# Five rows instead of seven in the ring of gathered rows, and half of the next unit's weights loaded and split one unit early

### Which function is being tuned?

```python
def _rgcn(x, edge_index, edge_type, weight, root, bias):
    src, dst = (edge_index[0], edge_index[1])
    msgs = x[src]
    out = x @ root + bias
    for r in range(8):
        mask = (edge_type == r).astype(x.dtype)
        sums = jax.ops.segment_sum(msgs * mask[:, None], dst, num_segments=n)
        cnt = jax.ops.segment_sum(mask, dst, num_segments=n)
        mean = sums / jnp.maximum(cnt, 1.0)[:, None]
        out = out + mean @ weight[r]
    return out
u = _rgcn(x, edge_index, edge_type, weight, root, bias)
z = jnp.concatenate([u, x], axis=1) @ w_gate + b_gate
h = jnp.tanh(u) * z + x * (1.0 - z)
```

### Which lines change?

The ring of gathered rows has five places (the four of `room` and one of `os`). The two places in `xn` become `unit_first`, into which the first four weight pieces of the next unit are loaded as soon as the current unit's first four pieces are split. The other four pieces are loaded over wl's second half in one DMA. The last row tile of each unit takes its pieces in the order 4 to 7, 0 to 3. ScalarE copies pieces 0 to 3 to wh after the second last slot of the old unit, and pieces 4 to 7 after the second slot of the new unit; VectorE subtracts in the same two groups, after steps 0 and 2 of the four slots at the unit's end. In the first row tile of units 1 to 3 the two slots come after pieces 1 and 3, not after 5 and 7.

```diff
-RING1 = 7
+RING1 = 5
@@ slot_steps
     if m == 0:
-        return 5, 7
+        return (1, 3) if j else (5, 7)
@@
-        y_at = [("room", i * D) for i in range(4)] + [("xn", D), ("xn", 0), ("os", 0)]
+        y_at = [("room", i * D) for i in range(4)] + [("os", 0)]
+        unit_first = place("unit_first", "xn", [P, 4, HALF])
@@ SyncE
+            def unit_begins(j, src):
+                if j == 1:
+                    for done in relation_stores():
+                        sp.wait_ge(*done)
+                else:
+                    sp.wait_ge(wl_ready, 8 * (SPLIT_ROOT + j - 1) + 4 + 1)
+                sp.dma_start(unit_first[:], wide(src[0:4 * P, :])).then_inc(unit_in[0], 16)
+
+            def unit_ends(j, src):
+                sp.wait_ge(w_free, W_FREE_ROOT + 7 * j - 3)
+                sp.dma_start(unit_raw[:, 4:8, :], wide(src[4 * P:8 * P, :])).then_inc(unit_in[1], 16)
+
             def next_unit(j, src):
-                sp.wait_ge(w_free, W_FREE_ROOT + 7 * j - 3)
-                sp.dma_start(unit_raw[:, 0:4, :], wide(src[0:4 * P, :])).then_inc(unit_in[0], 16)
-                sp.wait_ge(w_free, W_FREE_ROOT + 7 * j - 1)
-                sp.dma_start(unit_raw[:, 4:6, :], wide(src[4 * P:6 * P, :])).then_inc(unit_in[1], 16)
-                sp.wait_ge(v_full, V_ROOT + j * NT)
-                sp.dma_start(unit_raw[:, 6:8, :], wide(src[6 * P:8 * P, :])).then_inc(unit_last_in, 16)
+                unit_begins(j, src)
+                unit_ends(j, src)
@@ TensorE
-                    for k in range(KD):
+                    order = [4, 5, 6, 7, 0, 1, 2, 3] if m == NT - 1 else list(range(KD))
+                    for n, k in enumerate(order):
...
-                        if k in slot_steps(j, m):
-                            sum_slot(slots_before(j, m) + slot_steps(j, m).index(k))
+                        if n in slot_steps(j, m):
+                            sum_slot(slots_before(j, m) + slot_steps(j, m).index(n))
@@ ScalarE
-                if s + 1 in UNIT_END:
-                    j = UNIT_END.index(s + 1) + 1
-                    for k in range(KD):
-                        if k in (0, 4):
-                            act.wait_ge(unit_in[k // 4], 16 * j)
-                        if k == 6:
-                            act.wait_ge(unit_last_in, UNIT_LAST + 16 * j)
+                if s + 2 in UNIT_END:
+                    j = UNIT_END.index(s + 2) + 1
+                    act.wait_ge(unit_in[0], 16 * j)
+                    for k in range(4):
+                        if k < 3:
+                            act.wait_ge(w_free, W_FREE_ROOT + 7 * j - 7 + 4 + k + 1)
+                        else:
+                            act.wait_ge(v_full, V_ROOT + j * NT)
+                        copy(wh[:, k, :], unit_first[:, k, :]).then_inc(wh_ready, 1)
+                if s - 1 in UNIT_END:
+                    j = UNIT_END.index(s - 1) + 1
+                    act.wait_ge(unit_in[1], 16 * j)
+                    for k in range(4, KD):
                         copy(wh[:, k, :], unit_raw[:, k, :]).then_inc(wh_ready, 1)
@@ VectorE
-                    if i == CHANGE - AHEAD - 1 and j < 3:
-                        for k in range(KD):
+                    if j < 3 and i in (0, 2):
+                        for k in range(2 * i, 2 * i + 4):
+                            part = unit_first if k < 4 else unit_raw
                             dve.wait_ge(wh_ready, 8 * (SPLIT_ROOT + j + 1) + (k + 1))
-                            v.tensor_tensor(wl[:, k, :], unit_raw[:, k, :], wh[:, k, :].bitcast(F32), ALU.subtract).then_inc(wl_ready, 1)
+                            v.tensor_tensor(wl[:, k, :], part[:, k, :], wh[:, k, :].bitcast(F32), ALU.subtract).then_inc(wl_ready, 1)
```

More of the change, by code:

```diff
@@ L1383, in _ @@
                         pe.wait_ge(gate0_kept, G_KEPT + (j - 2) * NT + m - 1)
-                    for k in range(KD):
+                    order = [4, 5, 6, 7, 0, 1, 2, 3] if m == NT - 1 else list(range(KD))
+                    for n, k in enumerate(order):
                         if m == 0:
                             pe.wait_ge(wl_ready, 8 * (SPLIT_ROOT + j) + (k + 2))
-                        mm(o, xh[:, m, k, :], wh[:, k, :], start=(k == 0), stop=False)
+                        mm(o, xh[:, m, k, :], wh[:, k, :], start=(n == 0), stop=False)
                         mm(o, xl[:, m, k, :], wh[:, k, :], start=False, stop=False)
-                        last = mm(o, xh[:, m, k, :], wl[:, k, :], start=False, stop=(k == KD - 1))
-                        if k == KD - 1:
+                        last = mm(o, xh[:, m, k, :], wl[:, k, :], start=False, stop=(n == KD - 1))
+                        if n == KD - 1:
                             last.then_inc(v_full, 1)
```

### Where does the old version spend its time?

How to read it: one execution, slowest core, us unless ns; L and a number is a source line. 1 busy time by engine, 2 the same in 40 slices (tenths; PEclk the granted TensorE clock), 3 DMA queues, 4 the chain that set the end, 5 groups by cost and what they waited for, 6 DMA issues and landing times.

```text
span 2655.5 us, 30483 instructions
## 1 busy us (share of the span) xinstructions
PE 2367.7 (89%) x9992; PEld 1773.3 (67%) x9992; DVE 1620.3 (61%) x2517; ACT 991.6 (37%) x1763; POOL 885.7 (33%) x843
## 2 busy tenths in 40 slices
PE   6349688889699998999999999999999898995998
PEld 3115233346587776877888888888787676874786
DVE  8126266665545548654555555456888889775665
ACT  3001122224344434321122122215789887544333
POOL 3740466620110223555640000004345563211543
PEclk9669799899799998999999999999999998997999
DMA  4001456641554537445435533536778886438785
GB/s 150 1 1 47 150 174 183 181 119 70 193 151 132 188 116 288 167 149 193 159 114 179 172 137 134 202 130 226 238 240 280 288 297 233 159 123 298 275 287 200
DMA packets 196050, 466.16 MB, mean 176 GB/s; under 512 B 29705, under 2 KB 30473, under 8 KB 195929
## 3 DMA queue, kind: packets, MB, share of 16 engines
q1 hardware_dynamic: 98248, 213.31, 23.1%
q0 software_dynamic: 64272, 190.20, 22.3%
q10 hardware_dynamic: 33408, 61.13, 6.1%
HBM read 364.20 MB, written 105.98 MB: 177 GB/s over the span
## 4 chain that ended last, share of the span: by engine, by line
PE 79%; DVE 7%; another core or an unknown queue 5%; DMA 3%; issue 3%; ACT 2%; DVEq 0%; SPq 0%; POOL 0%; ACTq 0%; POOLq 0%
PE pair L1351 8%; PE pair L1349 8%; PE pair L1350 8%; PE pair L1104 6%; PE pair L1367 3%; PE pair L1370 3%; PE pair L1387 3%; PE pair L1388 2%; PE pair L1389 2%; PE pair L1086 2%; PE pair L1067 2%; PE pair L1206 2%; PE pair L1204 2%; PE pair L1205 2%
## 5 line engine op out<-in xcount | busy, mean ns | idle before, releaser
L1528 ACT ACTIVATE sq_h<-quad 128x512 fp32r<-128x512 f32 x196 | 120.5, 632 | 463.3 <-PE pair L1351 437.2
L1349 PE MATMUL pair<-sq_h,xh 128*128 128x512 f32 x700 | 274.2, 392 | 5.8 <-DVE sq_l L2509 3.8
L960 POOL DMA_INDIRECT rows_y<-y_rows,l_row x184 | 209.9, 1141 | 207.1 <-PE pair L1370 178.7
L1351 PE MATMUL pair<-sq_l,xh 128*128 128x512 f32 x700 | 273.1, 390 | 0.0
L1350 PE MATMUL pair<-sq_h,xl 128*128 128x512 f32 x700 | 273.0, 390 | 0.0
L2597 DVE SCALAR_TENSOR_TENSOR low_y<-rows_y,l_inv,high_y 128x1024 fp32r<-128x1024 f32 x184 | 234.2, 1284 | 48.2 <-ACT high_y L1528 43.7
L903 POOL DMA_INDIRECT XT<-h_rows,l_src x184 | 178.3, 969 | 205.6 <-DMA h_rows<-OS 115.8
L1528 ACT ACTIVATE high_y<-rows_y,l_inv 128x1024 fp32r<-128x1024 f32 x184 | 210.5, 1144 | 42.1 <-PE pair L1370 27.1
L937 POOL DMA_INDIRECT inv_ring<-inv_count,at_ring x184 | 192.9, 1048 | 74.9 <-issue 56.4
L2202 DVE TENSOR_TENSOR U<-pair,U 128x512 f32 x184 | 127.0, 690 | 120.2 <-PE pair L1104 76.8
L1104 PE MATMUL pair<-XT,XN 128*128 128x504 f32 x368 | 199.4, 677 | 0.0
(11 more groups left out here) (391 smaller groups left out, 5614.1 us busy)
## 6 DMA issues: line engine op xcount, KB each, us to landing
quad<-in_L_gnn_weight SPq DMA_DIRECT2D x28, 1024.0 KB
xh<-sum_parts SPq DMA_DIRECT2D x14, 1280.0 KB
xl<-sum_parts SPq DMA_DIRECT2D x14, 1280.0 KB
y_rows<-u ACTq DMA_DIRECT2D x70, 256.0 KB
tok_raw<-in_L_ffn_w SPq DMA_DIRECT2D x8, 2048.0 KB
tok_raw<-in_L_ffn_w SPq DMA_DIRECT2D x16, 1024.0 KB
x_rows<-X SPq DMA_DIRECT2D x20, 512.0 KB, 6.4
pair<-pair_rows SPq DMA_DIRECT2D x18, 512.0 KB
```

Of the source, the lines that this page charges most:

```text
L960: pool.indirect_dma_start(rows_y[s % RING1][:], None, y_rows, bass.IndirectOffsetOnAxis(ap=l_row8[:, s:s + 1], axis=0)).then_inc(y_in[s % ...
L1349: mm(o, high[:, k, :], sq_h[:, k, :], start=(k == 0), stop=False)
L1351: last = mm(o, high[:, k, :], sq_l[:, k, :], start=False, stop=(k == KE - 1))
L1528: return nc.scalar.activation(dst, src, func, **kw)
```

### How long did it take before?

| what | value |
|---|---|
| median of three runs | 2656.83 us |
| the profiled execution | 2657.39 us, its span 2655.5 us |
| mean granted clock of TensorE | 0.944 |
| TensorE busy | 2367.7 us, 89% of the span |
| four units and the sum, first to last matmul | 1808.5 to 2234.4 us |
| a dense matmul step in this stage, by the chain | 0.23 us, and 0.43 us at the low clock |
| a slot's four matmuls, by the chain | 0.90 us |
| high_y on ScalarE, low_y on VectorE | 1.14 us, 1.28 us |
| adding a pair of slots into X on VectorE | 1.22 us |
| adding a dense tile into X on VectorE | 0.68 us |
| one piece of wh, one piece of wl | 0.62 us, 0.68 us |
| weight DMAs at a unit's end, to landing | 9.1 to 13.5 us |

### What was predicted before the run?

The prediction took TensorE to bound the stage, idling where units change. It forecast 8 us saved at the changes less 4 us charged for the shorter ring, net 4 us less: 2653 us, range 2643 to 2666.

### Did it help?

Change in run time: +0.83%.

Ten runs of the changed kernel have a median of 2682.38 us (2677.59 to 2691.16), ten of the kernel before 2658.69 us. The ratio is 1.0083, with a 95% interval of 1.0062 to 1.0105. The profiled execution took 2681.88 us.

A forecast was written before the change was run, and what follows sets the result against it.

The forecast's parts named there:

- a place is held 8.1 us, so five slots of 1.9 us (9.5 us) cover it: Ring of five, units 2 and 3: quiet gather 4.3 us plus 1.14 + 1.28 + 0.9 and hand-overs, under 9.5 us.
- The ring charged with 4 us, all in unit 3: Gather ring, unit 3: two places fewer are 3.8 us less of reserve, charged as 4 us.
- The prediction's way to slower: Last two units: gathers over 5.7 us, about 95 slots lose 0.15 us each, saving shrinks, near 2665 us; slower 0.27.
- A full DMA as the ring's only danger: Units 2 and 3: five places suffice until other loads fill the DMA, as in unit 3 at share 1.03.
- 8 us saved where one unit changes to the next: Three unit changes: TensorE idle 15 instead of 19.8 us, plus 3 of 7 us of clock given back.
- ScalarE's wait for the last weight DMA would go: Unit changes: loading half the weights a unit earlier removes ScalarE's 2.6 us wait for their last DMA.
- 15 were forecast: Three unit changes: TensorE idles 5 us at each, 15 instead of 19.8 us, because VectorE's order stays.
- ScalarE's four copies for the next unit ahead of an old unit's slot: Unit changes: four early copies (2.5 us) stand ahead of the last old slot, so some 3 us are lost.
- The clock half given back: Unit changes: idle gaps lower the clock, costing 5 us and about 2 more; 3 of the 7 us return.

### Why was the prediction wrong?

The main cause of the slowdown is the ring of five rows. The stage works through four units of dense products, 0 to 3, with the sum over the edges woven in as slots, and each slot needs one gather into one place of the ring. With the ring cut from seven to five and nothing else changed, the kernel took 2676.1 us against 2659.5 us on the same chip (ratio 1.0051, 1.0022 to 1.0079), and its stage of four units grew by 19.1 us; the changed kernel's stage grew by 20.8 us. In units 2 and 3 a slot's place was held for some 10.6 us, from the start of its gather to the end of its matmuls, and five of them gave a slot each 2.13 us (76.5 us for 36 slots of unit 2), where the kernel before had needed 1.91.

- *The step that failed: a place is held 8.1 us, so five slots of 1.9 us (9.5 us) cover it.* The 8.1 us rested on the very first gather of the stage, 4.3 us from its start to its reader, when no other gather had been in flight. Measured where ScalarE did wait for it, a gather took 5.5 us in units 0 and 1, 6.6 us in unit 2, 6.9 us in the quiet part of unit 3, and 9.4 us while the gate's weights loaded (medians of the gathers that were waited for; the changed kernel). With 6.6 us the same sum is 6.6 + 1.14 + 1.28 + 0.9 + 0.5 = 10.4 us, over 9.5. The form of the sum was right; its first term, the gather, was mis-sized, since it was taken in the wrong place. With 5.5 us it is 9.3 us, under the 11.3 us that five slots take in units 0 and 1, and there the time didn't change at all. The Trainium skill (DMA: Bandwidth & Descriptors, Anatomy of one DMA) has a transfer from GpSimd at about 2.0 us plus its bytes at 436 GB/s, which for 512 KB is an estimate of 3.2 us. With 0.96 us of GpSimd's instruction ahead of it that makes 4.2 us, which agrees with the quiet 4.3 us of the first gather and not with the 6.6 us of unit 2, where the measurement decides. The kernel before had rows that show a loaded gather's size: near its end, with seven places, five gathers were waited for that had taken 9.3 to 10.9 us, such as this one of 10.6 us:

```profile
2176.73 1.98 POOL L960 DMA_INDIRECT rows_y<-y_rows,l_row  x1 [0.34 <-PE pair L1370]
...
2187.37 1.15 ACT L1528 ACTIVATE high_y<-rows_y,l_inv 128x1024 fp32r<-128x1024 f32 x1 [1.61 <-DMA rows_y<-y_rows,l_row]
```

- *The ring charged with 4 us, all in unit 3.* Five places alone cost 8.3 us in unit 2, 3.1 in the quiet part of unit 3 and 9.0 in its end, where the gate's weights load. The prediction's way to slower named the right condition, gathers of over 5.7 us in the last two units, but gave it 0.15 us a slot, where unit 2 shows 2.13 - 1.91 = 0.22 us a slot, and the end of unit 3 its 9.0 us on top. The time it gave, 2665 us, doesn't follow from its own terms either: 95 slots of 0.15 us are 14 us, which on top of 2653 us is 2667 us, and more with the saving shrunk.
- *A full DMA as the ring's only danger.* In unit 2 the DMA was busy 0.82 of the time, less than the 0.87 before, and ScalarE waited for gathers that had begun only when their place came free. What the shorter ring lacked there was time for gathers in flight, not bandwidth. Nor does each place cost its share: with six places and nothing else changed the kernel took 2657.3 us against 2659.5 us (ratio 0.9984, 0.9952 to 1.0016).
- *8 us saved where one unit changes to the next.* The three changes became 1.8 us longer. That ScalarE's wait for the last weight DMA would go was right: before it waited 12.8 us in all for weights in this stage, after it never did, and TensorE's wait for wl went from 1.6 us to nothing. But TensorE still idled 18.5 us at the three changes, where 15 were forecast and 19.8 were measured before. Part of the reason was named, ScalarE's four copies for the next unit ahead of an old unit's slot: with the copies made after it the three changes were 5.0 us shorter (kernel 2675.3 us), 2.0 of them less idle time and the rest the same work at a higher clock. The rest was missed: ScalarE now waits for a gather instead, 3.1 us at the first change, where the DMA was busy 0.97 of 1882 to 1887 us and also carried the unit's 1 MB load. The line is

```profile
1887.03 1.15 ACT L1538 ACTIVATE high_y<-rows_y,l_inv 128x1024 fp32r<-128x1024 f32 x1 [3.08 <-DMA rows_y<-y_rows,l_row]
```

- *The clock half given back.* It took more instead. Around the three changes the windows of the kernel before and then of the changed one read (the first pair of numbers behind the stretch is its length and TensorE's busy time, the last three are the clock, the DMA share and GB/s):

```profile
1880.00:1915.00 35.00, 28.87 (x111) 22.41 (x110) 28.25 (x30) 26.35 (x45) 13.21 (x12) 0.90 0.70 243
1980.00:2015.00 35.00, 30.25 (x123) 23.69 (x123) 30.46 (x31) 28.90 (x49) 15.51 (x14) 0.95 0.75 263
2090.00:2130.00 40.00, 31.12 (x122) 23.56 (x121) 32.21 (x32) 31.50 (x56) 18.73 (x16) 0.91 0.75 273
```

```profile
1875.00:1910.00 35.00, 29.33 (x111) 22.33 (x110) 29.01 (x30) 26.73 (x48) 16.34 (x13) 0.85 0.74 254
1975.00:2010.00 35.00, 29.31 (x113) 22.31 (x112) 28.98 (x31) 26.74 (x47) 19.14 (x13) 0.85 0.71 243
2095.00:2135.00 40.00, 32.84 (x124) 24.34 (x123) 33.34 (x33) 33.45 (x60) 20.51 (x16) 0.87 0.72 247
```

A window's length times (1 - clock) is what the lower clock withheld: some 9 us in the three before and 16 us after. Part of that time was idle anyway: TensorE's idle time fell by 1.3 us while the changes grew by 1.8, so I estimate that 3 us went to the same work at a lower clock. These are single executions; over all of them the mean granted clock was 0.944 (12 of the changed kernel) and 0.946 (28 of the kernel before). Nearer, around the first change of the changed kernel:

```profile
1887.00:1892.00 5.00, 1.99 (x4) 1.11 (x4) 2.06 (x2) 3.79 (x7) 1.03 (x2) 0.77 0.92 317
1892.00:1897.00 5.00, 2.67 (x6) 1.72 (x7) 3.71 (x5) 4.93 (x11) 2.26 (x2) 0.50 0.46 155
```

After 3 us of idle TensorE the clock stands at its lower level, as after the longer gap of the kernel before (0.54 from 1904 to 1910 us). There TensorE was busy all the time from 1904 on and the clock was back 7 us after it fell; here it idled another 2.3 us from 1892 to 1897, and the clock was back 10 us after it fell.

What stays open: the rest of the change, beside the ring, adds 1.7 us to the stage by the two profiles. By the medians it would be some 7 us (23.7 us against 16.6), but the intervals of the two ratios overlap (1.0022 to 1.0079 and 1.0062 to 1.0105), so its size isn't settled. The clock blurs it further: over the stage its mean was 0.96 in the changed kernel and 0.98 with the ring alone, which is more than those 1.7 us, and no run tells whether the new order or the chance of one execution made it so. That the gathers' wait at the changes comes from the weight load beside them was read from the profile; it wasn't tried with the load moved. Nor was the early load tried with seven places, since the memory doesn't hold both.

### What carries over to other kernels?

Before taking places from a ring, work out how long one is held, with the transfer's time read in the busiest stretch that the ring serves, divide by the new number of places, and compare with the pace of the engine that bounds: here 10.4 / 7 and 10.4 / 6 lay under 1.91 us and 10.4 / 5 above it, so the first place taken was free and the second cost 20 us of the stage (444.7 against 424.4 us). While the gate's weights loaded, the same sum with 9.4 us gives 13.2 us, which by seven is 1.9 us a slot and by six 2.2 us, and there even the ring of six lost 2.6 us. Where places are to spare nobody waits for a transfer, and the time from its start to its reader is only an upper bound, 8.2 us in unit 2 of the kernel before (median); its real size shows only at the few that are waited for, so look for those in the busy stretches. Work put ahead of the last items of an old stage, here 2.2 us of copies three times, delays them: moved behind them it made the three changes 5.0 us shorter in the one profile taken, 3 us of it through a higher clock.

### What did the runs show of the hardware that was not expected?

- A gather of 128 rows of 4 KB took 4.3 us from the start of GpSimd's instruction to its reader when nothing else was in flight, 5.5 us at a DMA share of 0.71 (unit 1), 6.6 us at 0.82 (unit 2) and 9.4 us beside the gate's weights at 0.91 (medians of those that were waited for, in the changed kernel). The Trainium skill (DMA: Bandwidth & Descriptors, Latency and other measured facts) gives the access to HBM 0.2 us on average and 2 us at high load; that would go the same way as these numbers, but no run here takes that share apart from the queueing.
- A gather of 64 rows instead of 128 was not half as long: with five places in the changed kernel it took 5.4 us in unit 2, where the whole one took 6.6 us (medians of the five and the eight that were waited for, so of the slower ones), though the DMA share had fallen from 0.82 to 0.57 too. Much of a gather's time didn't go with its bytes.
